# First convolution: where SyncE's queue serves two tiles of taps, and in which order it loads columns and stores taps

## The edit

Only SyncE's stream in `stage_conv_first` changes. In a round it now serves the `taps` of the last tile of the round before and of the round's own first tile, and only then waits for the sums of the round before, stores them, loads the x rows, waits for the ring, and stores it; the other two tiles of taps follow. Within `taps` the load of columns is issued ahead of the four stores. The DMAs are the same in number and size, and no other engine's stream is touched.

```diff
         def taps(n):
             sp.wait_ge(tap_copied, 3 * (n + 2))
-            store_taps(sp, d, 1, n, tapped[n % 2], tap_stored[n % 2])
             if n + 2 < TILES:
                 load_columns(sp, d, 1, n + 2, columns[n % 2], columns_in[n % 2])
+            store_taps(sp, d, 1, n, tapped[n % 2], tap_stored[n % 2])
 
         for i in range(ROUNDS):
+            for n in range(max(0, i * W - 1), i * W + 1):
+                taps(n)
             if i:
                 sp.wait_ge(t1_ready, i)
+                sp.dma_start(token_tiles(d.t1, i - 1, W), t1[:]).then_inc(stored, 16)
             sp.dma_start(xt[:], token_tiles(d.x_tok, i, W)).then_inc(x_in, 16)
-            for n in range(max(0, i * W - 1), i * W + W - 1):
+            if i:
+                sp.wait_ge(q_ready, i)
+                for t in range(W):
+                    store_ring(sp, d, q, (i - 1) * (W * P) + t * P, t, stored)
+            for n in range(i * W + 1, i * W + W - 1):
                 taps(n)
-            if i < ROUNDS - 1:
-                sp.wait_ge(t1_ready, i + 1)
-                sp.dma_start(token_tiles(d.t1, i, W), t1[:]).then_inc(stored, 16)
-                sp.wait_ge(q_ready, i + 1)
-                for t in range(W):
-                    store_ring(sp, d, q, i * (W * P) + t * P, t, stored)
         taps(TILES - 1)
```

## The program it belongs to

```python
x = x + dcn(group_norm(x))       # per pixel and tap k: 4 corners at (y1, x1) .. (y2, x2)
#   value = (hh*hw*v1 + hh*lw*v2 + lh*hw*v3 + lh*lw*v4) * mask
#   out   = einsum('nhwkc,ock->nohw', value, dcn_w)
t = to_tokens(x)                 # 4 x 4096 tokens of 128
t = t + attention_and_ffn(layer_norm(t))      # 16 heads of 8; q = ring of products of cosines
t = t + mixture_of_experts(layer_norm(t))     # 64 experts choose 8 tokens each
```

## Where the time went without the edit

| | us |
|---|---|
| median of 3 runs | 7771.72 |
| lowest and highest run | 7770.18, 7775.32 |
| span of the profiled execution | 7878.3 |

### Its profile

How to read it: one execution, slowest core, us unless ns; L and a number is a source line. 1 busy time by engine, 2 the same in 40 slices (tenths; PEclk the granted TensorE clock), 3 DMA queues, 4 the chain that set the end, 5 groups by cost and what they waited for, 6 DMA issues and landing times. The chain is left out here.

```text
span 7878.3 us, 154169 instructions
## 1 busy us (share of the span) xinstructions
PE 6921.9 (88%) x58691; PEld 1859.1 (24%) x58691; DVE 4954.8 (63%) x12688; ACT 6811.0 (86%) x5455; POOL 1244.3 (16%) x1165
## 2 busy tenths in 40 slices
PE   4555799999999999999999999999999999999987
PEld 1444121111121222222221212222222212222224
DVE  5566555555555777777676767777775545454763
ACT  1222799999999999999999999999999999999971
POOL 1553111111111112111221111121210000000000
PEclk8777899999999999999999999999999999999997
DMA  6776575757566556656564545554643333232338
GB/s 214 208 210 185 125 167 138 171 137 166 141 159 147 147 135 169 154 131 157 124 144 112 138 115 132 120 136 113 145 117 77 98 74 92 69 98 64 99 98 265
DMA packets 1744564, 1080.93 MB, mean 137 GB/s; under 512 B 347914, under 2 KB 1645632, under 8 KB 1742828
## 3 DMA queue, kind: packets, MB, share of 16 engines
q1 hardware_dynamic: 1650972, 767.00, 40.2%
q0 software_dynamic: 92880, 304.42, 13.9%
HBM read 410.43 MB, written 190.83 MB: 76 GB/s over the span
## 5 line engine op out<-in xcount | busy, mean ns | idle before, releaser
L1255 ACT ACTIVATE e<-sc 128x1536 f32<-128x1536 f32 x4192 | 5715.2, 1604 | 193.2 <-PE sc L1157 121.7
L1189 PE MATMUL acc<-e,v_cur 128*9 128x512 f32 x25152 | 3341.7, 599 | 45.5 <-DVE acc_sb L1092 44.4
L1157 PE MATMUL sc<-b_unit,a_cur 32*128 32x512 f16 x14592 | 1916.7, 388 | 358.3 <-ACT e L1255 277.2
L1157 PEld LDWEIGHTS sc<-b_unit,a_cur 32*128 32x128 f16 x14592 | 472.6, 91 | 3826.3 <-ACT e L1255 2890.3
L1151 DVE STREAM_TRANSPOSE e_turned<-e_turned 128x1024 f32<-128x1024 f32 x896 | 1060.7, 1221 | 147.9 <-DMA e_turned<-e_kept 114.8
L1255 ACT ACTIVATE e_kept<-sc 128x1536 f32<-128x1536 f32 x672 | 960.6, 1567 | 63.0 <-PE sc L1157 32.1
L757 POOL DMA_INDIRECT room<-taps,idx_st x432 | 520.4, 1205 | 2109.0 <-ACT e L1255 890.2
L757 POOL DMA_INDIRECT corners<-taps,idx_st x441 | 435.1, 987 | 2052.3 <-ACT e L1255 1563.5
L1189 PE MATMUL acc<-e_kept,v_cur 128*9 128x512 f32 x4032 | 715.0, 611 | 0.0
L1189 PEld LDWEIGHTS acc<-e,v_cur 128*9 128x9 f32 x25152 | 394.3, 88 | 797.9 <-issue 730.8
L1180 PE MATMUL acc<-e_turned,v_cur 128*9 128x256 f32 x7168 | 472.2, 381 | 0.0
(11 more groups left out here) (421 smaller groups left out, 5222.5 us busy)
## 6 DMA issues: line engine op xcount, KB each, us to landing
e_turned<-e_kept SPq DMA_DIRECT2D x3584, 128.0 KB
taps<-conv_vals SPq DMA_DIRECT2D x256, 288.0 KB
taps<-cf_tapped SPq DMA_DIRECT2D x128, 288.0 KB
ew<-in_ew SPq DMA_DIRECT2D x12, 1024.0 KB, 7.8
ew<-in_ew SPq DMA_DIRECT2D x48, 256.0 KB, 6.8
x_ch<-in_x SPq DMA_DIRECT2D x4, 2048.0 KB, 12.6
qn<-q SPq DMA_DIRECT2D x64, 128.0 KB
ctx<-ctx_t SPq DMA_DIRECT2D x128, 64.0 KB
```

The costliest lines, as they stand in the source:

```text
L1157: last = self.nc.tensor.matmul(self.sc[k % self.SC][:, i, :], self.a[rows, t * P:(t + 1) * P], self.bst[u % 2][rows, :], start=True, stop= ...
L1189: last = self.nc.tensor.matmul(self.acc[32 * h:32 * h + self.E1, :], self.v[:, t, h, :], src, start=(i == 0), stop=(i == self.UNIT - 1))
L1255: self.nc.scalar.activation(out, self.sc[k % self.SC][:], ACT.Exp, scale=1.0 / HD ** 0.5).then_inc(self.exp_done, 1)
```

## Measured

Run time went down by 0.82%.

| | before | after |
|---|---|---|
| median of all runs, us | 7770.95 (4 runs, 7762.71 to 7775.32) | 7710.13 (4 runs, 7699.59 to 7716.42) |
| ratio | | 0.9918 [0.9907, 0.993] |
| span of the profiled execution, us | 7878.3 | 7706.8 |

The change is worth 60.8 us where 36.4 were forecast.

The account below looks back on a forecast made before the run. In the first convolution, TensorE was taken to wait for tile 1's columns, queued on SyncE behind the ring, in seven rounds. 40.2 - 10.3 + 6.5 = 36.4 us off the timed 7771.72 gave 7735 us, range 7711 to 7769.

Parts of the forecast that it names:

- F: Start of line 562, where VectorE has formed a round's sums; the path's start, passed seven times.
- X: TensorE's transposes of tile 1's samples, forecast to start with the samples; in the round shown 3.69 us late.
- third term: VectorE's idle time from F to tile 1's samples, 26.1 us in six rounds; a quarter, 6.5 us, given back.
- first term: X no longer waits for tile 1's columns but comes with the samples: 40.2 us gained over seven rounds.
- Rival (a): VectorE's idle time before tile 1's samples goes wholly, because stores of taps caused it: 7716 us, chance 0.14.
- The second term: Tile 1's transposes run cold after TensorE's idle stretch, 6.2 us a tile: 10.3 us lost over seven rounds.
- (e): Tile 1's transposes run wholly at half clock, leaving 21.2 us gained: 7750 us, chance 0.14.
- At nothing: Shifts of t1, x rows, rings and tap stores in SyncE's queue, taken as covered and priced at zero.
- (b): Gathers and moved stores fill the DMAs up to tile 1, VectorE idles 8.85 us a round: 7760 to 7778, chance 0.12.
- (c): Moved stores meet gathers inside the finish, VectorE idles 8.85 us more a round there: 7804 us, chance 0.07.
- (d): X is held by something else, such as ScalarE's late copies of tile 0: stays at 7772 us, chance 0.05.

Follow-up runs that it names:

- second trace of before: The kernel before, unchanged, run again for a trace: 7772.61 us, profile span 7770.8 us.
- third traces of before: The kernel before, unchanged, traced a third time: profile span 7764.2 us.
- the first trace: The profile of the kernel before that the prediction was made from, nothing changed: span 7878.3 us.
- the filler of 28: Changed kernel plus 28 matmuls without purpose on TensorE each round, between tile 1's taps and its wait for samples: 7693.04 us.
- Both fillers: Changed kernel plus 24 or 28 matmuls without purpose on TensorE each round, ahead of its wait for tile 1's samples: 7705.22 and 7693.04 us.
- the move alone: Against the kernel before, two tiles of taps served ahead of sums, x rows and ring, stores still ahead of columns: 7721.68 us.
- two moves: On the changed kernel: ScalarE's next corner before tile 3's copies, 7685.21 us; VectorE sampling two tiles before the sums, 7701.55 us; both, 7664.85 us.

## Afterwards

### Why the prediction was right in its path and short in its size

**The path: right.** F, ring, SyncE's queue, columns, taps, X, next F. Moving the one tile whose columns X waits for gave the gain, and the windows add up: from F to X the seven rounds took 260.49 us in the second trace of before (190.87 + 69.62) and 189.75 after, 70.7 less. From X to the next F, six rounds took 165.84 us (from the starts of lines 661 and 562) and 168.30 after. So in six rounds (226.29 + 165.84 before, 162.73 + 168.30 after) 61.1 us went, all of it between F and X, as forecast. Of the 70.7 us the stage's end keeps 63.4 (683.6 to 620.2): 2.5 are lost from X to the next F, 3.3 behind the seventh X, and the first F is 1.5 later.

**The step that failed: the third term, with the first.** "I give back a quarter, 6.5 us", of 26.1 us of VectorE's idle time. The whole of it was no part of the timed kernel: from F to samples the second and third traces of before take 27.1 to 27.4 us in every round, and after takes 26.9 to 27.2 to X. (27.14, the last round's value, which I took as the round without idle time, was the right one.) I could have seen that the two terms belong together. X was set by the columns, not by the samples, so what VectorE idled on the way was taken from the stretch behind it: 216.05 + 40.22 = 256.3 us in the first trace, 190.87 + 69.62 = 260.5 in the second. Without the idle time the kernel before is no faster, since X waits for the columns anyway, but in the kernel after X comes sooner by all of it. So the first term was too small (40.2, measured 69.6) and the third stood for nothing that the change could give back (6.5, measured 0). The sum from repeatable rows is 69.6 - 10.5 + 0 = 59.1, to which small column waits of the other tiles come; from the first trace alone, with the idle time taken as not there, 40.2 - 10.3 + 26.1 = 56.0. The prediction saw the sign of this, a span 106.6 us over the median, and wrote "I carry the microseconds over" without asking which rows were stretched. The second trace tells: the first F is 34.5 us earlier there, the part behind the stage's end 33.3 us shorter, and the six stretches from X to the next F take 165.84 us where the first trace has 209.40:

```profile
sum 209.40, PE 166.09 PEld 148.13 DVE 96.16 ACT 80.05 POOL 95.15; mean PE 27.68 PEld 24.69 DVE 16.03 ACT 13.34 POOL 15.86
```

From F to X nothing was longer, so the 26.1 us of the third term cost that execution nothing either. The mistake was to price them as if they did.

**Rival (a): nearly the right total, wrong cause.** It gives 7716 us because stores of taps stop hurting. But in the second trace of before the same stores are issued, from 451.91 on, inside VectorE's sampling of tile 1 (449.04 to 456.17), and it doesn't idle:

```profile
451.91 5.20 SPq L385 DMA_DIRECT2D taps<-cf_tapped  x4
```

Nor does a full DMA make it idle: the stretches right behind, samples to X, have a share of 1.01 to 1.08 in six rounds of seven, as high as where it idled in the first trace (1.05), and VectorE is busy in each for the 7 us that a tile's sampling takes everywhere. That (a)'s 56.0 us come near the measured 60.8 is luck: its 40.2 and 26.1 are the two parts of one stretch and nearly add up to the 69.6 of the repeats, whatever the stores do.

What did stretch the first trace stays open; no run brought it back. The Trainium skill ("Runtime: NRT & Kernel Launch", section "Instruction fetch mechanics") states that an engine's instructions are refilled in blocks by DMA, at a cost that is mostly hidden. The first trace speaks against refills as the cause of the idle time in at least four of the six rounds: from 300 to 650 us, where the 5.59 us of the earlier trace rows and the like of three other rounds lie, packets of two DMA queues are recorded, and none of the two of kind instruction (q8 and q14) that the page lists for the whole span:

```profile
q0 software_dynamic: 14086, 46.17, 41.7%
q1 hardware_dynamic: 63817, 26.80, 30.6%
```

**The second term: right.** 6.2 us a tile were forecast; the seven took 5.75, 5.62, 7.21, 6.40, 5.98, 5.76 and 5.72, together 42.4, against 31.95 in the second trace of before: 10.5 us lost where 10.3 were written. One of the seven, 7.21, lies above the 7 us that were named as a sign of (e). That the term lies on the path, the filler of 28 showed, with 11.3 us in six rounds. The row from the first tile was the right neighbour, and (e), the whole tile cold, did not come. The Trainium skill ("TensorE: Matmul & The Clock Gate", section "Loop structure matters more than you think") calls a long wait for DMA between matmuls the bad order. Both fillers agree, with a wait for VectorE in place of one for DMA: 5.91 us behind a gap of 3.12 us, 4.29 behind one of 0.56. Here the cold clock took back about a sixth of what the path gave (10.5 of 69.6), not more.

**At nothing: a gain was left out.** Line by line nothing became late: VectorE waits at F neither for x rows nor for the store of the sums, and ScalarE never for stores of taps. But "columns ahead of the stores" was booked as 1.2 to 1.4 us of delay for stores, and not as a gain for the columns of the other tiles. Those waited 9.3 us in nine places before (second trace), and with the move alone 18 us in 11. The queue rows of before had the sight of it: the load at 510.43 stands 5.7 us behind the start of the stores issued with it.

**Rivals (b) and (c): refuted by size of share.** The moved stores did fill the finish: the DMA share from F to the samples rose from 0.68 to 0.96 in the rounds shown. VectorE's busy time there was 177.14 us before and 176.86 after, in 190.87 and 189.75: no idle time at all came of it. **(d)** falls with X at the samples. The wanted sign "X within 0.2 us of the samples" is met in all seven; rounds were to be 66.7 us and are 55.2, off a trace whose own rounds of 71.9 were 65.3 to 65.4 in its repeats.

### What to carry to other kernels

A wait in a DMA queue's program holds every small load behind it: put the load that the next step needs ahead of the wait, and ahead of stores that nobody waits for; either alone moved the stage's end by about two thirds here (41 and 45 of 64 us). Before a sum is made from a trace, ask of every idle stretch that no engine ended whether it is in the timed runs too, above all when the span is over the timed median; idle time on a branch with slack is hidden before the change, and the sum of branch and slack is the number that holds. When the first wait goes, walk the chain again: two moves that shortened a round by about 1 us each gave 5 together, because each alone left one wait standing or put another in its place.

### What the hardware showed that I had not expected

- TensorE at 1.00 for 15.7 us, then idle for 3.1 us (granted 1.00 still), ran its next 2.0 us at 0.67 and the 2.0 us after at 0.50 (1.2 GHz); idle for 0.4 to 0.6 us it stayed at 1.00 for the 4.29 us of transposes that followed. So a filler that stopped 3 us short left the rounds as they were (55.2 us), and one that reached to within 0.6 us of the work shortened each by 1.9 us (53.4 against 55.3).
- DMA shares near 1 cost VectorE nothing in this stage: from F to the samples it was busy 25.35 of 27.29 us at a share of 0.68 (before), and 25.35 of 27.17 at 0.96 (after).
- A profiled execution can be longer than the timed ones by 1.4% (7878.3 us against 7770.95) and what marks it in its rows is idle time that "issue" or "remote" ends ("remote": a semaphore whose sender the profile does not name): 143.8 us ahead of the instructions on `cf_val` in the first trace, 4.9 and 5.7 in the two repeats, whose spans were 7770.8 and 7764.2 us.
